# A routed expert layer: one guarded body in place of two arms where the tile count is uncertain

### Which function is being tuned?

```python
# x: 16 x 256 x 256; _L0: each group of four features is turned by theta and phi
x = _L0_cond_ref(x, condB_theta, condB_phi)
# _L1: layer norm, norm over time, style from the subject, router, 8 experts, two for each token
h = h_norm * gamma[:, None, :] + beta[:, None, :]
h_flat = h.reshape(-1, D)                                  # 4096 x 256
probs = jax.nn.softmax(h_flat @ router_w, axis=-1)
gates, idx = jax.lax.top_k(probs, TOPK)                    # TOPK = 2
gates = gates / gates.sum(-1, keepdims=True)
combine = jnp.zeros((N, E), h_flat.dtype).at[jnp.arange(N)[:, None], idx].add(gates)
hid = jax.nn.relu(jnp.einsum('nd,edf->nef', h_flat, exp_w1) + exp_b1)   # FF = 1024
eout = jnp.einsum('nef,efd->ned', hid, exp_w2) + exp_b2
y = jnp.einsum('ned,ne->nd', eout, combine)
return x + y.reshape(x.shape)
```

### Which lines change?

In the loop over steps 31 to 38 each engine's step stood twice: if tile `s` is real, a version without further tests; else a version without the part of tile `s`, whose other parts each have a test. Now it stands once, and each of its three parts has its own test. The DMA queue's engine and GpSimd had one tested version already; only the way in which it is passed changes.

```diff
--- before.py
+++ after.py
@@ -273,14 +273,7 @@
 
             return counts[eng.engine] > t
 
-        def either(eng, step, s, u):
-
-            with eng.If(real(eng, s)):
-                step(s, u, True)
-            with eng.Else():
-                step(s, u, False)
-
-        def tile_loop(eng, step, unsure=either, first=0):
+        def tile_loop(eng, step, first=0):
 
 
 
@@ -293,7 +286,7 @@
                     step(s + u, PEEL + u, True)
             with eng.Fori(SURE - 1, MAXT, UNROLL) as s:
                 for u in range(UNROLL):
-                    unsure(eng, step, s + u, SURE - 1 + u)
+                    step(s + u, SURE - 1 + u, False)
             for s in range(MAXT, MAXT + STAGES - 1):
                 step(s, s, False)
 
@@ -390,19 +383,16 @@
                     load_tile(j, sp.value_load(table[0:1, T_BASE, j:j + 1], min_val=0, max_val=E * CAP))
 
             def step(s, u, sure):
-                if not exists(s, 0) or not later(s, len(EARLY)) or not sure:
+                if not exists(s, 0) or not later(s, len(EARLY)):
                     return
                 i = u % UNROLL
-                if later(s, UNROLL):
-                    sp.wait_ge(hin_t, s - (UNROLL - 1))
-                    sp.wait_ge(meta, s - (UNROLL - 1))
-                load_tile(i, sp.value_load(table[0:1, T_BASE, bass.ds(s, 1)], min_val=0, max_val=E * CAP))
-
-            def load_if_real(sp, step, s, u):
-                with sp.If(real(sp, s)):
-                    step(s, u, True)
-
-            tile_loop(sp, step, load_if_real)
+                with if_real(sp, s, sure):
+                    if later(s, UNROLL):
+                        sp.wait_ge(hin_t, s - (UNROLL - 1))
+                        sp.wait_ge(meta, s - (UNROLL - 1))
+                    load_tile(i, sp.value_load(table[0:1, T_BASE, bass.ds(s, 1)], min_val=0, max_val=E * CAP))
+
+            tile_loop(sp, step)
 
         @block.gpsimd
         def _(pool):
@@ -528,7 +518,7 @@
             outputs, adds = pool.alloc_register("outputs"), pool.alloc_register("adds")
             pool.reg_mov(outputs, PEEL - (STAGES - 1) + 1)
             pool.reg_mov(adds, 16 * ETB * (PEEL - (STAGES - 1)))
-            tile_loop(pool, step, lambda pool, step, s, u: step(s, u, False))
+            tile_loop(pool, step)
 
             pool.wait_ge(added, counts[pool.engine] * (16 * ETB))
 
@@ -636,12 +626,13 @@
             nc.scalar.copy(wts[:, 2 * WE:3 * WE], stage[:]).then_inc(w_high, 1)
 
             def step(s, u, sure):
-                if exists(s, 0) and sure:
-                    i = u % 2
-                    act.wait_ge(hin_t, s + 1)
-                    if later(s, 2):
-                        act.wait_ge(l1_done, (s - 1) * HB)
-                    nc.scalar.copy(hin_hi[:, i, :], hin_ps[i]).then_inc(hin_high, 1)
+                if exists(s, 0):
+                    with if_real(act, s, sure):
+                        i = u % 2
+                        act.wait_ge(hin_t, s + 1)
+                        if later(s, 2):
+                            act.wait_ge(l1_done, (s - 1) * HB)
+                        nc.scalar.copy(hin_hi[:, i, :], hin_ps[i]).then_inc(hin_high, 1)
                 if exists(s, 1):
                     with if_real(act, s - 1, sure):
                         t, i = s - 1, (u - 1) % 2
@@ -945,10 +936,12 @@
             half = FC * ET // 2
 
             def step(s, u, sure):
-                if exists(s, 0) and sure:
-                    i = u % 2
-                    dve.wait_ge(hin_high, s + 1)
-                    nc.vector.tensor_tensor(hin_lo[:, i, :], hin_ps[i], hin_hi[:, i, :], ALU.subtract).then_inc(hin_low, 1)
+                if exists(s, 0):
+                    with if_real(dve, s, sure):
+                        i = u % 2
+                        dve.wait_ge(hin_high, s + 1)
+                        nc.vector.tensor_tensor(hin_lo[:, i, :], hin_ps[i], hin_hi[:, i, :],
+                                                ALU.subtract).then_inc(hin_low, 1)
                 if exists(s, 1):
                     with if_real(dve, s - 1, sure):
                         t, i, k = s - 1, (u - 1) % 2, (u - 1) % UNROLL
@@ -1105,17 +1098,18 @@
             rank(len(GROUPS) - 1)
 
             def step(s, u, sure):
-                if exists(s, 0) and sure:
-                    i, k = u % 2, u % UNROLL
-                    pe.wait_ge(got_in[k], 16 * (s // UNROLL + 1) if isinstance(s, int)
-                               else ((s - k) * (16 // UNROLL) + 16))
-                    if later(s, 2):
-                        pe.wait_ge(hin_low, s - 1)
-                    for c in range(DC):
-                        for r in range(ETB):
-                            last = nc.tensor.transpose(hin_ps[i][:, c * ET + r * P:c * ET + (r + 1) * P],
-                                                       got[:, k, r, c * P:(c + 1) * P], ident[:])
-                    last.then_inc(hin_t, 1)
+                if exists(s, 0):
+                    with if_real(pe, s, sure):
+                        i, k = u % 2, u % UNROLL
+                        pe.wait_ge(got_in[k], 16 * (s // UNROLL + 1) if isinstance(s, int)
+                                   else ((s - k) * (16 // UNROLL) + 16))
+                        if later(s, 2):
+                            pe.wait_ge(hin_low, s - 1)
+                        for c in range(DC):
+                            for r in range(ETB):
+                                last = nc.tensor.transpose(hin_ps[i][:, c * ET + r * P:c * ET + (r + 1) * P],
+                                                           got[:, k, r, c * P:(c + 1) * P], ident[:])
+                        last.then_inc(hin_t, 1)
 
                 if exists(s, 1):
                     t, i = s - 1, (u - 1) % 2
```

### What did one profiled run look like?

How to read it: one execution, slowest core, us unless ns; L and a number is a source line. 1 busy time by engine, 2 the same in 40 slices (tenths; PEclk the granted TensorE clock), 3 DMA queues, 4 the chain that set the end, 5 groups by cost and what they waited for, 6 DMA issues and landing times.

```text
span 634.7 us, 13289 instructions
## 1 busy us (share of the span) xinstructions
PE 516.6 (81%) x4010; PEld 508.1 (80%) x4011; DVE 326.3 (51%) x806; ACT 255.4 (40%) x549; POOL 323.2 (51%) x307
## 2 busy tenths in 40 slices
PE   0454553748999999999999999999999988879562
PEld 0354553737999999999999999999999988878562
DVE  2899686646545364375535534653564373423110
ACT  5555551334234534435354435434344433323210
POOL 4353665779723584494367429543954481111111
PEclk9995555558999999999999999999999997979787
DMA  7664633274724235235325421633173222111111
GB/s 198 254 206 126 204 106 107 103 214 141 208 46 69 36 105 116 34 99 126 58 34 151 82 34 34 183 50 44 24 194 58 33 54 38 22 20 20 20 20 20
DMA packets 41760, 58.54 MB, mean 92 GB/s; under 512 B 5504, under 2 KB 35328, under 8 KB 41568
## 3 DMA queue, kind: packets, MB, share of 16 engines
q0 software_dynamic: 18208, 35.27, 24.2%
q1 hardware_dynamic: 23168, 22.38, 12.6%
q10 hardware_dynamic: 320, 0.04, 0.0%
HBM read 32.40 MB, written 25.28 MB: 91 GB/s over the span
## 4 chain that ended last, share of the span: by engine, by line
PE 72%; DVE 8%; issue 7%; DMA 5%; POOL 5%; ACT 2%; SPq 0%; POOLq 0%; ACTq 0%; DVEq 0%
PE ps L1133 35%; PE ps L1165 34%; POOL sent_rows L480 4%; PE ps L1116 3%; DMA stage<-in_L_cond_exp_w_dram 2%; DVE z L804 1%; DMA xin<-in_x_dram 1%; DMA sent_rows<-rows,slot_u 1%; DVE st_t L768 1%; DMA got<-sent_rows 1%; DVE st L760 1%; ACT wts L607 1%; DVE xr L754 0%; ACT rows L584 0%; PE ps L1053 0%
## 5 line engine op out<-in xcount | busy, mean ns | idle before, releaser
L504 POOL DMA_INDIRECT out_dram<-y,dest x74 | 127.7, 1726 | 232.0 <-ACT y L666 171.1
L1133 PE MATMUL ps<-hin_hi,wts 128*128 128x256 f32 x1184 | 228.5, 291 | 16.1 <-issue 13.2
L1165 PE MATMUL ps<-wts,hid_hi 128*128 x1184 | 217.1, 285 | 5.7 <-issue 5.7
L1133 PEld LDWEIGHTS ps<-hin_hi,wts 128*128 128x128 f32 x1184 | 192.2, 197 | 18.9 <-issue 17.3
L1165 PEld LDWEIGHTS ps<-wts,hid_hi 128*128 128x128 f32 x1184 | 184.3, 190 | 5.9 <-issue 5.9
L1133 PE MATMUL ps<-hin_lo,wts 128*128 128x256 f32 x592 | 170.5, 288 | 0.0
L1165 PE MATMUL ps<-wts,hid_lo 128*128 x592 | 168.0, 284 | 0.0
L654 ACT ACTIVATE hid<-ps,b 128x256 f32<-128x256 f32 x296 | 114.2, 485 | 95.3 <-DVE dest L963 60.0
L1133 PEld LDWEIGHTS ps<-hin_lo,wts 128*128 128x128 f32 x592 | 116.6, 197 | 0.0
L1165 PEld LDWEIGHTS ps<-wts,hid_lo 128*128 128x128 f32 x592 | 113.1, 191 | 0.0
L666 ACT ACTIVATE y<-y_raw,gate 128x256 f32<-128x256 f32 x74 | 33.6, 502 | 186.2 <-DVE y_raw L980 178.2
(11 more groups left out here) (166 smaller groups left out, 375.0 us busy)
## 6 DMA issues: line engine op xcount, KB each, us to landing
stage<-in_L_cond_exp_w_dram POOLq DMA_DIRECT2D x16, 1024.0 KB, 8.0
got<-sent_rows SPq DMA_DIRECT2D x37, 265.0 KB, 2.9
xin<-in_x_dram SPq DMA_DIRECT2D x8, 512.0 KB, 5.9
out_dram<-xr SPq DMA_DIRECT2D x8, 512.0 KB, 3.4
sent_rows<-pad_rows SPq DMA_DIRECT2D x9, 265.0 KB, 4.7
out_dram<-y,dest POOLq DMA_INDIRECT x74, 4.0
b_all<-in_L_cond_exp_b_dram SPq DMA_DIRECT2D x1, 1024.0 KB, 7.8
sent_rows<-rows,slot_u POOLq DMA_INDIRECT x64, 2.7
```

Source lines behind the costliest of these rows:

```text
L504: nc.gpsimd.indirect_dma_start(out=out, out_offset=bass.IndirectOffsetOnAxis(ap=dest[:, i, r:r + 1], axis=0), in_=y[:, i % 2, r, :], in_of ...
L1133: last = nc.tensor.matmul(hid_ps[:, k // 2, (k % 2) * ET:(k % 2 + 1) * ET], wts[:, off:off + P], part[:, i, tokens], start=(c == 0 and w = ...
L1165: last = nc.tensor.matmul(y_ps[i][:, r * D:(r + 1) * D], part[:, i, tokens], wts[:, bass.ds(off, D)], start=(k == 0 and part is hid_hi and ...
```

### How long did it take before?

| | |
|---|---|
| median of 3 runs | 639.13 us |
| profiled execution, its own time | 636.31 us |
| its span | 634.7 us |
| mean granted TensorE clock | 0.897 |
| TensorE matmul busy | 516.6 us (81%) |
| VectorE busy | 326.3 us (51%) |
| GpSimd busy | 323.2 us (51%) |
| ScalarE busy | 255.4 us (40%) |
| chain that ended last: TensorE | 72% |
| chain that ended last: issue | 7% |

### What happened to the run time?

Change in run time: -5.3%.

The changed kernel takes 604.19 us (median of 4 runs, 602.18 to 605.20), against 637.96 us before (4 runs). The ratio is 0.947, with a 95% interval of 0.944 to 0.950: 33.8 us, or 5.3%, faster. The profiled execution took 604.43 us with a span of 602.8 us.

The account below looks back on a forecast made before the run. TensorE was taken to set the time from 495 us on. 16.5 us of idle time and 6 us of clock made 22.5 us, from 639.1 to 617 us, with a range of 606 to 632 us.

Parts of the forecast that it names:

- TensorE sets the time there: From 495 us on, the chain of waits runs through TensorE's two layers, tile after tile.
- its idle "issue" time is the price of its code: TensorE's idle time waiting for no other engine, 25.9 us of a 140 us stretch, read as jumps over long code.
- The other engines' times hardly count: VectorE, ScalarE and GpSimd have slack where the change acts, so their times were expected hardly to count.
- the idle time that comes back: TensorE's issue time from 495 us on: 16.5 us expected back, in three parts, from removing the second arm.
- 6 of the 7.08 us at the first step without a new tile: At 588 us, the jump into the other arm goes and only four transposes are skipped: 6 us back.
- 2.5 of the 4.79 us at the last step: Last step: about 2.5 us back, not all, since it still jumps over the first layer.
- 8 of the other 14 us: Remaining issue time from 495 us on: about 8 us back, as real tiles no longer jump over the other arm.
- The clock: TensorE's clock falls after idle gaps; four slow stretches cost about 8.4 us, two or three should go: 6 us.
- The way to the other side: Each test stops TensorE's queue run-ahead: 14 us for tests, 6 for low clock, 12 saved; 647 us; slower chance 0.07.

### Why was the prediction wrong in size?

The cause of the gain is TensorE's code. With two arms its loop body over the uncertain tiles (two rounds of four steps) had 2694 instructions. Blocks of about 16 KB were fetched on the instruction queue all through both rounds (26 from 480 us on, 7 after the change), and TensorE stood idle between layers for 26.2 us (1.0 us after), with no other engine to wait for in 23.3 us of it. With one body of 1377 instructions the second round needs no fetch. That the blocks are TensorE's code shows when two arms are put back: 40 blocks on the whole run with them on TensorE alone, as before, and 21 with them on ScalarE and VectorE alone, as after. Two arms put back on TensorE alone took 638.4 us, practically all of the gain lost; put back on ScalarE and VectorE alone they took 604.6 us, nothing lost. 576 matmuls that never run, laid into TensorE's loop of the changed kernel in one block of 144 a step, took 625.1 us, so 20.9 of the 33.8 us come back with code that is never executed and one test a step.

- That TensorE sets the time there, and that its idle "issue" time is the price of its code: right, and shown by these three runs.
- The other engines' times hardly count: right, 604.6 against 604.2 us with their two arms.
- **Where it failed: the idle time that comes back.** The forecast was 16.5 us: 6 of the 7.08 us at the first step without a new tile, 2.5 of the 4.79 us at the last step, 8 of the other 14 us. The 7.08 us became 0.18 us. The last step still jumps over the first layer, as forecast, but the jump cost nothing, so all of the 4.79 us came back. The other pieces ahead of TensorE's matmuls were 12.0 us and are 0.8 us. With its waits for late results of other engines, TensorE's idle time from 495 us on fell from 26.2 to 1.0 us, so 25.2 us came back.
- The reason for this miss is that I priced jumps one by one by what they pass over. By the runs it counts more whether the body stays on the chip. The same never-run code cut into short blocks that stand apart took 623.6 us, like the long ones with 625.1 us, though some 5 to 6 us of the first and 2 us of the second are added tests (estimates). With the short blocks the last step's jump over the first layer cost 4.54 us, and the jump back to the loop's head about 6 us in two pieces; in the changed kernel both are free. A body of 1473 instructions was not fetched again in its second round, one of 1667, with one block of 144 never-run matmuls, was (seven blocks from 550 to 595 us, and 614.3 us in all). The loop over the tiles that always exist could have told this ahead: it has 1352 instructions of TensorE, and no block was fetched while it went round. The changed body has nearly the same size, so its idle time should have been read from there, near zero.
- The clock: four layers behind the gaps ran at a low granted clock, and 6 of some 8.4 us were forecast to come back. They had taken 8.00 to 8.51 us at a mean granted clock of 0.67 to 0.71; all four went to 5.8 to 6.0 us at 1.00, 9.3 us less. The term was too small for the same reason: every long gap went, so every dip of the granted clock went while TensorE worked.
- The way to the other side, each test stopping TensorE's run-ahead for about 1.2 us, which would have made the kernel slower: tests do cost time, but the size was wrong, and whether the run-ahead is the reason isn't shown. Six more tests a step took 613.7 us, about 1.5 us a step or 0.25 us each, with no fetch in the second round and no lower clock. The two more that the change adds are nearly hidden.

By the Trainium skill, "Runtime: NRT & Kernel Launch", section "Instruction fetch mechanics", instructions come in 16 KiB blocks, TensorE's buffer holds 2048 of them, and a taken branch whose target is outside the current window of two pages waits for a fetch. This case agrees on the blocks (0.66 MB in 40) and on idle time behind jumps. On the sizes the measurements decide, and they differ both ways: the body of 1667 instructions was fetched again here, and the jump back over the 1377 of the changed kernel, in whose first round six blocks had come, cost nothing and fetched nothing.

What stays open. The never-run code brings back 20.9 of 33.8 us, its tests included. That the rest belongs to entering the second arm in the last two steps (7.08 and 4.79 us of idle time before) fits but wasn't tried alone. In the loop's first round, when its code comes to the chip for the first time, the kernel before also lost some 6 us of its 26.2, and 2.2 us in a slow layer. Whether a body is still there from the round before can't count in that part; one block of 144 skipped matmuls a step showed 2.05 and 1.06 us there, so passing over code not yet fetched has a part of its own, which was not separated. The changed kernel fetched six blocks in that round with 0.38 us of issue, so a fetch as such needn't cost anything. A larger body of which every instruction runs wasn't tried, so it is not shown that size alone costs anything without jumps, and no run separates the size of 1667 instructions from its one long jump.

### What carries over to other kernels?

On the engine that sets the time, count the instructions of each loop body as well as its work: here one copy of the step under three tests beat two copies under one by 33.8 us. The smaller body stayed on the chip from the first round to the second, and left less code to jump over in the first. Idle time called issue together with blocks on the instruction queue in the later rounds of a loop is the sign to look for, and a loop of the same size in the same kernel without such blocks tells what is left after the cure. Tests are not free: two more a step were nearly hidden, six more cost about 1.5 us a step.

### What did the runs show of the hardware?

- TensorE held loop bodies of 1352, 1377 and 1473 instructions between rounds: no block was fetched for them in the later rounds. With bodies of 1667, 2537 and 2694 instructions blocks came in the second round too (7 from 550 to 595 us, 10 from 550 to 600 us, 16 from 550 to 635 us). The larger three all had long jumps in them.
- Six blocks fetched in the first round of the body of 1377 instructions came with 0.38 us of issue time, so fetching code while it runs for the first time, without long jumps, was nearly free here.
- A test that skips one matmul costs about 0.25 us of TensorE's time, once there are six in a row (pieces of 1.49 to 1.83 us in place of 0 to 0.41 us; 0.20 us each by the whole time).
- Behind long idle time TensorE's granted clock fell from its high level (2.4 GHz): the next 48 matmuls took 7.2 to 8.6 us at a mean granted clock of 0.65 to 0.80, in place of 5.6 to 6.0 us at 1.00. The length of the idle piece alone doesn't tell when: a piece of 1.78 us, in the run with 144 never-run matmuls in each step, was followed by a layer of 7.49 us (0.77), and one of 1.83 us, in the run with six more tests, by a layer of 5.96 us (1.00).
